# The last feed-forward tile in token halves at the two layer boundaries, and the down product made whole half by half

**Profiler page.** How to read it: one execution, slowest core, us unless ns; L and a number is a source line. 1 busy time by engine, 2 the same in 40 slices (tenths; PEclk the granted TensorE clock), 3 DMA queues, 4 the chain that set the end, 5 groups by cost and what they waited for, 6 DMA issues and landing times. The chain is left out here.

```text
span 399.4 us, 7716 instructions
## 1 busy us (share of the span) xinstructions
PE 368.2 (92%) x2547; PEld 171.3 (43%) x2547; DVE 340.3 (85%) x754; ACT 327.8 (82%) x398; POOL 84.5 (21%) x93
## 2 busy tenths in 40 slices
PE   4996999998999999999999899999999999899992
PEld 2672332332323232333232234333435878677771
DVE  5989888899998889999789998899898887959654
ACT  2367899999999999999999999989886756556561
POOL 4158320000100000100000010112025344618151
PEclk9997999999999999999999999999999999999997
DMA  6156395942423111422311210000000000000001
GB/s 165 34 163 202 108 262 172 330 126 64 130 83 102 39 39 39 134 89 75 96 34 46 70 48 0 2 2 1 2 1 2 0 0 2 26 0 28 0 29 30
DMA packets 18051, 27.69 MB, mean 69 GB/s; under 512 B 3400, under 2 KB 9288, under 8 KB 18024
## 3 DMA queue, kind: packets, MB, share of 16 engines
q1 hardware_dynamic: 14776, 21.32, 17.8%
q0 software_dynamic: 3248, 6.03, 5.5%
HBM read 20.00 MB, written 7.34 MB: 68 GB/s over the span
## 5 line engine op out<-in xcount | busy, mean ns | idle before, releaser
L659 ACT ACTIVATE p_sb<-ps 128x1024 f32<-128x1024 f32 x272 | 252.8, 1116 | 8.8 <-PE ps L1146 8.7
L1167 PE MATMUL ps<-p_sb,v_quad 128*9 128x512 f32 (+3 forms) x1280 | 145.1, 536 | 0.0
L838 DVE TENSOR_SCALAR p_sb<-p_sb 128x1024 f32<-128x1024 f32 x192 | 127.4, 692 | 13.4 <-ACT p_sb L659 12.6
L1146 PE MATMUL ps<-q_st,k_st 48*128 48x512 f32 (+3 forms) x640 | 114.1, 426 | 11.7 <-ACT p_sb L659 6.1
L1146 PEld LDWEIGHTS ps<-q_st,k_st 48*128 48x128 f32 x640 | 52.6, 185 | 113.9 <-ACT p_sb L659 101.1
L847 DVE SCALAR_TENSOR_TENSOR p_sb<-p_sb,msk 128x512 f32<-128x512 f32 (+1 forms) x80 | 47.2, 590 | 5.7 <-ACT p_sb L659 5.6
L519 POOL TENSOR_TENSOR v_quad<-v_all,zeros 128x144 f32<-128x144 f32 x16 | 11.0, 693 | 170.6 <-PE ps L1167 170.6
L719 ACT ACTIVATE gf<-ps,sc_sb 128x512 f32<-128x512 f32 x32 | 22.1, 689 | 30.3 <-PE ps L1244 30.3
L1167 PEld LDWEIGHTS ps<-p_sb,v_quad 128*9 128x9 f32 x1280 | 20.9, 89 | 46.9 <-issue 32.7
L848 DVE TENSOR_SCALAR p_sb<-p_sb 128x512 f32<-128x512 f32 (+1 forms) x80 | 38.4, 481 | 0.0
L515 POOL TENSOR_TENSOR rstd<-var_eps,neg_half 128x4 f32<-128x4 f32 x13 | 17.4, 1338 | 90.6 <-DVE var_eps L740 90.6
(11 more groups left out here) (123 smaller groups left out, 368.8 us busy)
## 6 DMA issues: line engine op xcount, KB each, us to landing
q_st<-q_parts SPq DMA_DIRECT2D x24, 192.0 KB
k_st<-k_parts SPq DMA_DIRECT2D x48, 96.0 KB
q_parts<-part SPq DMA_DIRECT2D x32, 64.0 KB
k_parts<-part SPq DMA_DIRECT2D x32, 64.0 KB
w_hi<-in_h POOLq DMA_DIRECT2D x1, 2048.0 KB, 14.7
w_all<-in_h SPq DMA_DIRECT2D x1, 2048.0 KB, 10.0
k_st<-k_parts POOLq DMA_DIRECT2D x16, 96.0 KB, 2.8
q_st<-q_parts POOLq DMA_DIRECT2D x8, 192.0 KB, 3.9
```

Source lines behind the costliest of these rows:

```text
L659: act.activation(p_sb[:, s % PBUF, 2 * half:2 * half + 2, :], ps[:, slot:slot + 2, :], ACT.Exp, scale=SCALE).then_inc(exp_done, 1)
L838: i = dve.tensor_scalar(p, p, LO, HI, ALU.max, ALU.min)
L1146: i = pe.matmul(ps[:, 2 * slot + bank, first:first + TILE - c0], k_st[rows, kb // NB, key:key + 128], q_st[rows, t, hp * TILE + c0:(hp + 1 ...
L1167: i = pe.matmul(ps[32 * head:32 * head + VW, B_ACC + t % 2, c0:], v_quad[:, kb, head, :], p_sb[:, s % PBUF, 2 * unit + bank, first:first + ...
```

**Timings so far.**

- median of 3 runs: 401.71 us (400.49 to 401.73)
- profiled execution, its own time: 401.22 us
- its span in the trace: 399.4 us
- mean granted TensorE clock: 0.984 of full speed
- TensorE matmul (PE) busy: 368.2 us (92%)
- VectorE (DVE) busy: 340.3 us (85%)
- ScalarE (ACT) busy: 327.8 us (82%)

**Task.**

```python
h = silu(tlin(x, w1_w, w1_s)) * tlin(x, w2_w, w2_s)     # 128 -> 512
h = gelu(tlin(h, h1_w, h1_s), approximate=False)        # 512 -> 512
h = gelu(tlin(h, h2_w, h2_s), approximate=False)        # 512 -> 512
y = tlin(h, w3_w, w3_s)                                 # 512 -> 128
x = x + layernorm(y)
```

**Change tried.** In the last tile, the products h1 3 and h2 3 are made as two halves of 256 tokens, the first half whole in its old bank, then the second half in bank 0. ScalarE and VectorE deal with each half by itself. The product h2 0 (first reader of h1 3) and the down product (first reader of h2 3) are made half by half as well: all eight matmuls of the first 256 tokens, then all eight of the second. New semaphores (`first_mm`, `first_act`, `first_low`) announce the first halves; the old ones announce the second.

```diff
+        B_SECOND = 0
...
+        def in_halves(kind, stage, m):
+
+            return (("h1", MB - 1), ("h2", MB - 1)).index((stage, m)) + 1 if kind == "last" and stage in ("h1", "h2") and m == MB - 1 else 0
+
+        def half_tile(half):
+            return slice(half * TILE // 2, (half + 1) * TILE // 2)
...
-                    act.wait_ge(ff_mm, done("mm", t, kind, prev, pos))
+                    nth = in_halves(kind, stage, m)
+                    if nth:
+                        act.wait_ge(first_mm, nth)
+                    else:
+                        act.wait_ge(ff_mm, done("mm", t, kind, prev, pos))
...
+                        if nth:
+                            for half in range(2):
+                                cols = half_tile(half)
+                                src = ps[:, B_SECOND if half else (pos + 1) % FF_BANKS, 0:TILE // 2]
+                                if half:
+                                    act.wait_ge(ff_mm, done("mm", t, kind, prev, pos))
+                                act.activation(g_f[gelu_buffer(pos)][:, cols], src, ACT.Gelu, scale=scale)
+                                act.activation(g_h[gen][:, m, cols], src, ACT.Gelu, scale=scale).then_inc(ff_act if half else first_act, 1)
+                            continue
...
+                        nth = in_halves(kind, stage, m)
+                        if nth:
+                            for half in range(2):
+                                cols = half_tile(half)
+                                dve.wait_ge(*((ff_act, done("act", t, kind, prev, pos)) if half else (first_act, nth)))
+                                dve.tensor_tensor(g_l[gen][:, m, cols], g_f[gelu_buffer(pos)][:, cols], g_h[gen][:, m, cols].bitcast(F32),
+                                                  ALU.subtract).then_inc(g_low if half else first_low, 1)
+                            continue
...
+            def half_product(bank, dst, half, terms, with_lo, first_ready=None):
+
+                for k, (ready, w, wh, ah, al) in enumerate(terms):
+                    if k == MB - 1 and half == 0 and first_ready is not None:
+                        ready = first_ready
+                    if ready is not None:
+                        pe.wait_ge(*ready)
+                    for low, v in enumerate((ah, al)):
+                        start, stop = k == 0 and not low, k == MB - 1 and low == 1
+                        if with_lo:
+                            i = pe.matmul(ps[:, bank, dst], w, v[:, half_tile(half)].bitcast(F32), start=start, stop=stop)
+                        else:
+                            i = pe.matmul(ps[:, bank, dst], wh, v[:, half_tile(half)], start=start, stop=stop)
+                return i
...
             def down_last(terms, with_lo):
 
-                def add(k, low, half, start, stop):
-                    _, w, wh, ah, al = terms[k]
-                    v = (al if low else ah)[:, half * TILE // 2:(half + 1) * TILE // 2]
-                    dst = ps[:, TAIL_DOWN[half], 0:TILE // 2]
...
-                for k in range(MB - 1):
-                    pe.wait_ge(*terms[k][0])
-                    for low in (False, True):
-                        for half in range(2):
-                            add(k, low, half, k == 0 and not low, False)
-                pe.wait_ge(ff_act, done("act", NT - 1, "last", "mid", h2[MB - 1]))
                 for half in range(2):
-                    add(MB - 1, False, half, False, False)
-                pe.wait_ge(*terms[MB - 1][0])
-                for half in range(2):
-                    add(MB - 1, True, half, False, True).then_inc(tail_mm, 1)
+                    half_product(TAIL_DOWN[half], slice(0, TILE // 2), half, terms, with_lo, (first_low, 2)).then_inc(tail_mm, 1)
...
+                        if in_halves(kind, stage, m) == 1:
+
+                            pe.wait_ge(ff_dve, TOTAL["first", "dve"] + (NT - 1) * TOTAL["mid", "dve"])
+                        elif in_halves(kind, stage, m) == 2:
+                            pe.wait_ge(ff_act, done("act", t, kind, prev, FFN_PLAN.index(("h1", MB - 1, 0))))
...
-                        product(bank, terms, with_lo)
+                        if in_halves(kind, stage, m):
+                            for half in range(2):
+                                half_product(B_SECOND if half else bank, slice(0, TILE // 2), half, terms, with_lo).then_inc(ff_mm if half else first_mm, 1)
+                        elif kind == "last" and (stage, m) == ("h2", 0):
+                            for half in range(2):
+                                i = half_product(bank, half_tile(half), half, terms, with_lo, (first_low, 1))
+                            i.then_inc(ff_mm, 1)
+                        else:
+                            product(bank, terms, with_lo)
```

More of the change, by code:

```diff
@@ L326, in build @@
         o_out = sem("o_out")
+        first_mm = sem("first_mm")
+        first_act = sem("first_act")
+        first_low = sem("first_low")
         tail_mm = sem("tail_mm")
```

**Outcome.** The edit hardly moved the run time (-0.42%).

The changed kernel took 399.48 us in the median of 7 runs (397.88 to 399.69), the kernel before 401.67 us in 7 runs (400.40 to 405.49). The ratio is 0.9958 with a 95% interval of 0.9940 to 0.9977: 0.42% faster, or 1.7 us of 401.67 (0.9 to 2.4 us). The medians by themselves lie 2.2 us apart, a ratio of 0.9945, inside that interval.

The account below looks back on a forecast made before the run. The prediction took the last feed-forward tile's waits as the bound, every stage on the path to the end. The first copy gains 1.85 us, the second half costs at most 0.1: 1.8 us, 401.7 to 399.9 us, range 399.0 to 401.0.

Parts of the forecast that it names:

- First boundary: Where h1 ends and h2 begins: with halves, the first h2 product ends near 382.3 instead of 382.8 us, 0.5 us gained.
- Cost of halving: In the products made as halves: paired half-width matmuls, each with its own weight load, add about 0.1 us per product.
- Second boundary: Where h2 ends and down begins: the copy of down's first half starts near 389.1 instead of 390.98 us, 1.85 us gained.
- The later second half costs at most 0.1 us: At down's end: second half turned by 391.2 us, against 391.15 when VectorE would begin it, costing at most 0.1 us.
- The rest of the tail follows unchanged: After down's halves: everything to the end keeps its course, leaving 1.8 us gained in all, 401.7 to 399.9 us.
- The rival, weight loads that pace the half-width matmuls: On TensorE: 0.19 us per matmul lengthens h1, h2 and down by some 1.2 us each, 403.7 us; slower had 0.05.
- The estimates for half-width operations: On ScalarE and VectorE: two half-width ScalarE operations taken at 0.84 us, half the 0.70 us subtraction at 0.42 us.

**Why the prediction was right or wrong.**

The time was right: forecast 399.9 us and 1.8 us gained, measured 399.48 us and a ratio worth 1.7 us. That the total comes so near is in part luck: two differences outside the last tile, neither of them forecast, nearly cancel. The gain itself is made in the last tile, and its main cause is the second boundary, where h2 ends and the down product begins (the first is where h1 ends and h2 begins). h1 3 and h2 3 are the products of the last of four blocks of these layers, h2 0 the first product that reads h1 3. Before, the last h2 product, its two GELUs, the subtraction that gives the low part and the last matmuls of down ran one behind the other, and the whole tail behind them. With halves there alone (h2 3 in two halves and down made whole half by half), the stretch from the start of h1 3 to the last add fell from 18.02 to 16.82 us, of 16.41 us that the whole change reached. With halves at the first boundary alone (h1 3 and h2 0) it was 17.59 us.

- **First boundary, 0.5 us.** Forecast was that the first h2 product ends half a microsecond sooner. Measured 0.42 us in the changed kernel's trace, 0.43 us over the stretch with that boundary alone. The low parts of h1 3 came as forecast, but TensorE waited twice, once for the block before, h1 2, whose subtraction VectorE took up late after the statistics of the tile before. After each wait the next matmul came 0.22 us later instead of 0.12 us.
- **Cost of halving, 0.1 us per product.** Forecast was that two half-width matmuls take a little longer than a whole one. Right. h1 3 took 1.91 us for sixteen half-width matmuls where eight whole ones took 1.82 us.
- **Second boundary, 1.85 us for the first copy.** Forecast was that down's first half is whole, and its copy to SBUF starts, while the second half is still being made. The mechanism was right, the term too large. The first copy came 1.65 us sooner, counted from the start of h1 3. Of the 0.2 us between, 0.08 us are the first half's low part, later by what the first boundary gained less, and 0.1 us the slower first matmul after the wait for it.
- **The later second half costs at most 0.1 us.** Forecast was that VectorE would hardly wait for down's second half. Right. VectorE took up the second half 1.61 us sooner than before, still straight behind the first. Splitting h2 3 and the new order of down gain most together: added to the first boundary, the halves of h2 3 alone brought 0.55 us, the new order of down alone cost 0.18 us, both together brought 1.18 us.
- **"The rest of the tail follows unchanged": the step that failed.** It held on VectorE (4.07 us from the first statistics to the last add, before and after). It did not hold for the store: from the last add to the end of the span 3.22 and 3.18 us passed in two executions before, 3.91 and 4.19 us after. By my reading, one DMA engine moves an instruction packet first and its share of the store behind it; the packet was longer, 1.34 and 1.66 us where it was 0.96 us in the first execution before. In the second execution before it took 1.3 us but came earlier, ahead of the last add's end. Why it is longer with the change stays open.
- **What made up for it was not forecast.** The last tile began 0.77 and 1.09 us earlier in the two pairs of traces, and that lead was there already 48 us into the program, in a part that the change does not touch. Whether the change has to do with it is open; runs of the kernel before on one chip lie up to 3.0 us apart. So the total is nearer to the forecast than its terms are: 1.61 us in the last tile against 1.8, plus 0.77 us of lead, less 0.69 us at the store.
- **The rival, weight loads that pace the half-width matmuls,** did not come. Sixteen half-width matmuls of h1 3, with weights changing every pair, were 0.12 us apart, though each load lasts 0.19 us. Its price of 403.7 us was not added up well either: 401.7 less 1.8 plus 1.2 us for each of h1, h2 and down is 403.5 us, and four products are made of half-width matmuls: h1 3, h2 0, h2 3 and down.

The estimates for half-width operations held. GELU took 0.47 to 0.48 us for 256 columns where 512 took 0.69, the subtraction 0.43 us where 512 took 0.69. The Trainium skill gives an ACTIVATE with one pointer operand as some 280 ns plus 0.83 ns per column ("ScalarE: Activation LUTs", section "What ACT_TABLE_LOAD costs"); the trace agrees, as an estimate from these figures is 0.49 and 0.71 us.

**What to carry to other kernels.**

Where two layers meet with nothing else to run, splitting the producer's last block pays in full only when its reader can use the first half by itself (here 1.18 us, and 0.55 us without that): halve the product, what is done to it, and the order in which the next product is made whole, all together. Read such a boundary by the chain of waits: after the change it stays on the engine that has the work, here TensorE from 370.85 to 389.63 us. Then look at the timeline for stops of 0.1 to 0.3 us, which a chain does not show. And measure the last tile, its run-up and the final store apart: each of the outer two moved by 0.7 to 1.1 us here, beside an effect of 1.6 us.

**What the runs showed of the hardware that was not expected.**

- The last store's landing goes with when, and for how long, an instruction packet occupies the DMA queues: 2.8 us with a packet of 0.96 us, 3.3 us with 1.28 us, 3.8 us with 1.66 us, for the same 128 KB. All three packets began 0.4 to 0.6 us after the last add.
- TensorE's first matmul after a wait is followed by the next one after 0.22 us instead of 0.12 us (379.95 and 380.17; 387.95 and 388.17, 256 columns), so each short stop costs 0.1 us beyond its length here.
